# A two-layer sequence model on eight cores: the order of work between its layers

## The chip, the cores and the metric

The kernel runs on the eight cores of one Trainium2 chip. Every core runs the same program on its own share of the tokens, and no core talks to another. The metric is the device time of the slowest core in microseconds (us). Each core has five engines that work side by side: TensorE (PE, matrix products into eight accumulation banks), VectorE (DVE), ScalarE (ACT), GpSimd (POOL) and SyncE (SP, which issues transfers). An engine takes its own instructions in order; semaphores order them across engines.

## The reference

The input x has 32 sequences of 256 tokens with 128 channels (8192 tokens). Four residual steps follow, each closed by a layer norm over the channels:

```python
x = LN(x + scan(x))      # softplus deltas, cumulative decay, h = exp(Acum) * cumsum(Bshift); h@Wc + x@Wd
x = LN(x + chanmix(x))   # token shift, sigmoid(xr@Wr) * (relu(xk@Wk)**2 @ Wv)
x = LN(x + attn(x))      # q, k, v = sigmoid(4 * (BN(x@W) - 1)); out = (q*k) @ (v^T v per head) @ Wp + bp
x = LN(x + moe(x))       # 32 experts of 64, top 6 of 4 groups of 8, plus a shared block of 256; relu squared
```

BN is a batch norm over all 8192 tokens: each of the branches q, k and v needs the mean and the variance of x@W over the whole batch. The kernel gets these from the Gram matrix of x (128 x 128) and the sum of x over the tokens: for a centred weight row w the second moment is w G w, so the three products W G are multiplied by W elementwise and summed along the row.

## The kernel before, in words

**Layer 1** (first_layer) is the scan and the channel mixing. Every core does it for all 8192 tokens, in 16 chunks of 512, since the batch norm of layer 2 needs the Gram matrix of all of them; its own 1024 tokens come first. A planner function (steps) takes a list of pairs (a lag or a rule, and a function) and calls the functions of a step in the order of the list, so each engine's list is its order of work; a pair whose rule is ("part", 0, 5) runs once, at step 5. In y (L337) and y_early (L320) TensorE accumulates a chunk's output of the scan step in one bank: x@Wd, then constant rows (bias and the like: rows 96 to 99 of the stacked weights, the other 96 rows multiplied by zeros that GpSimd had set), then the state times Wc. GpSimd makes these weights at the start (L803 to L828): it centres them, splits them in a high and a low part, and counts its steps in the semaphore wst_ready, on which TensorE waits for 5 before its steps. center_bp (L689) subtracts the mean from the rows of the bias bp on VectorE; the result is used first in layer 2.

**Layer 2** (second_layer) runs on the core's own 1024 tokens, in two chunks c = 0, 1, each with two halves n of 256 tokens. Its order is written out by hand, per engine.
- TensorE: the three products W G with the mean as a 129th column, all in one bank (L1101); raw q and k of both chunks (L1106); turns of v (L1110); v^T v per batch (L1117); its product with Wp (L1123); O, the attention output, eight products (L1129, after s_qk and s_mp); four filler matmuls (L92, keep_clock); the turns of the normed x3, each behind a filler (L1138); per chunk a filler and the logits of the router (L1148), with the first two matmuls of up 0 between the chunks; and then the ups.
- VectorE: the branch columns (L1352 to L1369): a scaled gamma column, a copy of the means, the three products with their row sums, the square of the means (L1360), variance, then the factors; the copies of v (L1373), the masks (L1377), q times k (L1384); O plus the own tokens (L1395), variances (L1401), the squares of chunk 1 (L1412), the scaling to x3 of chunk 1 (L1418), the low part of x3 (L1421); and the router's choice (L881 to L925).
- ScalarE: high parts of the up weights in eight cuts (L1230, five early, three late), six sigmoids (L1238), copies, squares of chunk 0, x3 of chunk 0, copies of x3.
- GpSimd: two low parts of the up weights (L1293; low = raw minus rounded, in eight cuts of 288 columns); the power -0.5 of the variances (L1300); three lows; bp added to the own tokens of each chunk (L1306, the own adds); three lows; the four powers for the x3 norms (L1313); then squares of the ups.

The sums of the semaphore dv count VectorE's steps; at DV_END = 12 the sigmoids may start. The experts' weights are 18 blocks of 128 hidden units (16 routed, two shared). A block's up is three matmuls into one bank: high weights times high x (L1097), low weights times high x (L1098), high weights times low x (L1160). There are 36 ups (18 blocks, two chunks), the shared blocks first; 24 run before the router's weights are first needed, and TensorE then alternates ups with downs (L1181).

## Time and profile before

| | us |
|---|---|
| median of three timed runs | 213.62 |
| lowest, highest | 212.8, 215.51 |
| the profiled execution | 213.41 |
| its span on the slowest core (core 5) | 211.6 |
| spans of the eight cores | 209.1 to 211.6 |
| TensorE busy on that core | 197.9 (94%) |
| VectorE busy | 164.4 (78%) |
| ScalarE busy | 144.3 (68%) |
| GpSimd busy | 123.1 (58%) |

The span runs from the first to the last instruction of a core; the execution's own time is 1.8 us longer. Busy is the time in which an engine had an instruction under way; a stalled instruction counts as busy.

### The profile page before, as it was taken

Reading aid. Unit: us, or ns where it says so; the run is one execution under the profiler, and the core shown is the slowest. Engines: PE = TensorE matmul, PEld = TensorE weight load, DVE = VectorE, ACT = ScalarE, POOL = GpSimd, SP = SyncE. Lnnn points to the kernel's source line nnn. Section 1 sums busy time; section 2 is a strip of 40 time slices with the busy share of each in tenths; the row PEclk is TensorE's granted clock in tenths of the full one; section 3 lists DMA queues with packets and bytes.
Section 4 is the critical chain, followed back from the end, with each engine's and each line's share of the span. In section 5 each row is a group of like instructions: output and inputs, shape, how many; then the busy total and the mean of one; then the engine's idle time right before and its main releaser. Section 6 shows DMA issues by size and latency. Waiting matters only on the chain. (4 is left out here: it accounts for less than half of the span.)

```text
span 211.6 us, 3985 instructions; the slowest of 8 cores (209.1 to 211.6 us)
## 1 busy us (share of the span) xinstructions
PE 197.9 (94%) x1195; PEld 146.1 (69%) x1195; DVE 164.4 (78%) x451; ACT 144.3 (68%) x431; POOL 123.1 (58%) x153
## 2 busy tenths in 40 slices
PE   7979999989999989999999988999999899999990
PEld 6545677867889979899977864878886445554450
DVE  1287669899999999999989955767997554888844
ACT  3274899886989979899986858777997823330200
POOL 7273044697985999777775447855999121231202
PEclk9996999999999999999999999999999999999997
DMA  5998932340140002400000000000000169999101
GB/s 127 281 322 252 350 125 64 85 74 5 28 109 16 2 0 53 101 0 3 0 2 3 2 0 2 3 0 2 0 0 3 25 163 211 211 211 196 32 24 50
DMA packets 9620, 16.58 MB, mean 78 GB/s; under 512 B 1786, under 2 KB 5854, under 8 KB 8958
## 3 DMA queue, kind: packets, MB, share of 16 engines
q1 hardware_dynamic: 9088, 15.80, 29.0%
q0 software_dynamic: 112, 0.39, 1.1%
q8 instruction: 10, 0.16, 0.3%
q10 hardware_dynamic: 398, 0.12, 0.3%
q14 instruction: 12, 0.10, 0.1%
HBM read 13.69 MB, written 0.66 MB: 68 GB/s over the span
## 5 line engine op out<-in xcount | busy, mean ns | idle before, releaser
L1319 POOL TENSOR_TENSOR relu_sq<-relu 128x512 f32<-128x512 f32 x23 | 24.6, 1088 | 23.6 <-ACT relu L1263 23.5
L1263 ACT ACTIVATE relu<-bank 128x512 f32<-128x512 f32 x36 | 20.6, 598 | 15.3 <-PE bank L1160 15.0
L521 ACT ACTIVATE x_tok<-bank,rstd 128x128 f32<-128x128 f32 x64 | 18.2, 368 | 4.4 <-issue 3.7
L384 PE MATMUL bank<-squares,k_sq 128*128 128x128 f32 x128 | 18.0, 283 | 2.1 <-DVE k_sq L669 1.7
L134 POOL TENSOR_TENSOR norm_rstd<-norm_var_eps,norm_power 128x4 f32<-128x4 f32 x16 | 18.5, 1153 | 2.0
L797 POOL TENSOR_TENSOR diff<-x_ch_sb 128x512 f32<-128x512 f32 x16 | 18.7, 1172 | 1.2 <-ACT x_ch_sb L527 1.2
L149 ACT ACTIVATE x_tok<-z,norm_rstd 128x128 f32<-128x128 f32 x54 | 17.4, 407 | 1.9 <-POOL norm_rstd L134 1.9
L791 POOL TENSOR_TENSOR rstd<-var_eps,power 128x4 f32<-128x4 f32 x16 | 17.7, 1107 | 1.3
L404 PEld LDWEIGHTS bank<-x_tok 128*128 128x128 f32 x112 | 14.5, 191 | 5.3 <-issue 5.3
L384 PEld LDWEIGHTS bank<-squares,k_sq 128*128 128x128 f32 x128 | 15.5, 191 | 3.7 <-DVE k_sq L669 3.4
L788 POOL TENSOR_SCALAR var_eps<-square_sum 128x4 f32<-128x4 f32 x16 | 3.6, 225 | 24.6 <-ACT square_unused L513 24.6
L1097 PE MATMUL bank<-x_hi,up_hi 128*128 128x512 f32 x36 | 17.9, 496 | 0.0
L513 ACT ACTIVATE square_unused<-bank 128x128 bf16<-128x128 f32 x64 | 17.2, 308 | 0.6 <-PE bank L333 0.6
L317 PE MATMUL bank<-wd_centered,x_ch 128*128 128x128 f32 x128 | 17.3, 278 | 0.1
L375 PEld LDWEIGHTS bank<-squares,xr 128*128 128x128 f32 x128 | 15.9, 192 | 1.9 <-issue 1.6
L375 PE MATMUL bank<-squares,xr 128*128 128x128 f32 x128 | 16.9, 275 | 0.0
L317 PEld LDWEIGHTS bank<-wd_centered,x_ch 128*128 128x128 f32 x128 | 15.6, 192 | 1.8 <-issue 1.2
L661 DVE SCALAR_TENSOR_TENSOR xk<-diff,channel_columns,x_ch_sb 128x512 f32<-128x512 f32 x16 | 13.7, 858 | 3.9 <-POOL diff L797 3.7
L369 PE MATMUL bank<-xk,squares 128*128 128x512 f32 x32 | 16.4, 595 | 0.0
L513 ACT ACTIVATION_READ_ACCUMULATOR square_unused<-bank 128x1 f32 x64 | 15.4, 242 | 0.0
L404 PE MATMUL bank<-x_tok 128*128 128x129 f32 x112 | 14.8, 276 | 0.0
L682 DVE SCALAR_TENSOR_TENSOR z<-z,x_tok 128x512 f32<-128x512 f32 x16 | 14.1, 879 | 0.5
(229 smaller groups left out, 511.9 us busy)
## 6 DMA issues: line engine op xcount, KB each, us to landing
weights_wide<-combine_rows SPq DMA_DIRECT2D x10, 512.0 KB, 14.3
x_ch<-in_xT SPq DMA_DIRECT2D x3, 1024.0 KB, 12.5
h_stacked<-h_hi SPq DMA_DIRECT2D x24, 64.0 KB, 2.0
up_raw<-in_up SPq DMA_DIRECT2D x1, 1152.0 KB, 18.1
dn<-in_dn SPq DMA_DIRECT2D x1, 1152.0 KB, 20.4
x_ch<-in_xT SPq DMA_DIRECT2D x2, 512.0 KB, 6.9
h_stacked<-h_lo SPq DMA_DIRECT2D x12, 64.0 KB, 2.0
out<-up_raw SPq DMA_DIRECT2D x4, 128.0 KB, 1.9
```

The lines of the kernel that those rows point to most:

```text
L134: pool.tensor_tensor(self.rstd[par][:, :], self.ve[par][:, :], self.power[:, :], ALU.pow).then_inc(self.rstd_done, 1)
L317: last = e.matmul(Y[p][:, k * P:(k + 1) * P], xT[:, c * CH + k * P:c * CH + (k + 1) * P], wd[:, :], start=(k == 0), stop=False, skip_group ...
L375: last = e.matmul(RP[:, k * P:(k + 1) * P], xr[p][:, k * P:(k + 1) * P], sq("W_r"), start=True, stop=True)
L384: last = e.matmul(VP[:, k * P:(k + 1) * P], k2[p][:, k * P:(k + 1) * P], sq("W_v"), start=True, stop=True)
L404: last = e.matmul(GP[:, 0:D + 1], normed(c)[:, k, 0:D], normed(c)[:, k, :], start=(c == 0 and k == 0), stop=(c == NCH - 1 and k == TT - 1) ...
L513: e.activation(junk[:, k, :], Y[p][:, k * P:(k + 1) * P], ACT.Square, accum_out=ss[p][:, k:k + 1]).then_inc(s_ss, 1)
L521: e.activation(x1k[c % 3][:, k, :], Y[p][:, k * P:(k + 1) * P], ACT.Copy, scale=rstd1[p][:, k:k + 1]).then_inc(normed1, 1)
L791: e.tensor_tensor(rstd1[p][:, :], ve1[p][:, :], power[:, :], ALU.pow).then_inc(s_rstd1, 1)
L797: e.tensor_tensor(bv(diff[p][:, :]), x1T[p][:, :, 1:T + 1], x1T[p][:, :, 0:T], ALU.subtract).then_inc(s_diff, 1)
L1097: e.matmul(U[g % 3][:, :], m["up_hi"][:, j, :], xh[c][:, :], start=True, stop=False, skip_group_check=True)
L1263: e.activation(r[g % NR][:, :], U[g % 3][:, :], ACT.Relu).then_inc(s_r, 1)
L1319: e.tensor_tensor(h2[g % NH][:, :], r[g % NR][:, :], r[g % NR][:, :], ALU.mult).then_inc(s_h2, 1)
```

## The change

Seven edits, in both layers:
- The constant rows of y: a new tile wc_constant_rows_wide repeats the four constant rows four times along the columns, so that one matmul of 4 rows by 512 columns takes the place of four of 100 rows by 128. GpSimd makes it with one copy after the stacked weights (wst_ready is then 6), and TensorE waits for 6. The memset of the zero rows goes.
- center_bp goes from the start of VectorE's step 5 to the end of its step 11.
- The branch sums: three matmuls of one column give the means first, and the three products W G go to three banks, each with its own signal. VectorE takes the square of the means before the products, and each product when its bank is done. Raw q of both chunks comes before raw k, and k waits until VectorE has read the products, which stand in k's banks.
- O goes to four banks, one for each half, and each add of own tokens waits for its half.
- GpSimd: the two own adds first, then the power, lows 0 to 2, a wait for q times k of both chunks, lows 3 to 5, the four powers for x3, lows 6 and 7.
- The cuts of the up weights are taken in another order: the cut with the shared blocks first; each up waits for the highs and lows that it reads.
- Four fillers ahead of chunk 1's turns and two ahead of the logits go, and the low matmul of up 0 follows the logits of chunk 1.

```diff
         wst_part = z[2][0:STK, 0, :]
+        wconst = sb("wc_constant_rows_wide", [STK, CH], F32R)
         n2 = Norm2(ctx, nc)
...
-                for k in range(TT):
-                    last = e.matmul(Y[p][:, k * P:(k + 1) * P], hs[:, 0:P], wst[:, :], start=False, stop=False, skip_group_check=True)
-                last.then_inc(rows_mm, 1)
+                e.matmul(Y[p][:, :], hs[3 * HID:STK, 0:P], wconst[3 * HID:STK, :], start=False, stop=False,
+                         skip_group_check=True).then_inc(rows_mm, 1)
                 e.wait_ge(s_h, c // 2 + 1)
...
             delta_pre(2)
-            e.wait_ge(wst_ready, 5)
+            e.wait_ge(wst_ready, 6)
             e.wait_ge(wc4_ready, 3)
-            e.wait_ge(h_ones_set, 2)
+            e.wait_ge(h_ones_set, 1)
             e.wait_ge(edges_set, EDGES)
...
             steps([
-                (("scan", 4), decay_b), (("part", 2, 3), h_low), (("part", 0, 5), center_bp),
+                (("scan", 4), decay_b), (("part", 2, 3), h_low), 
                 (("scan", 5), decay_sums), (3, square_k), (2, mix), (4, stats2), (("part", 0, 20), center_late),
...
                 (("part", 4, 2), soft_sum), (3, gate), (("part", 3, 1), soft_sum),
-                (("scan", 3), state_sums), (3, residual)
+                (("scan", 3), state_sums), (3, residual), (("part", 0, 11), center_bp)
             ])
...
             e.memset(hs[3 * HID:STK, :].bitcast(F32), 1.0).then_inc(h_ones_set, 1)
-            e.memset(hs[0:3 * HID, 0:P].bitcast(F32), 0.0).then_inc(h_ones_set, 1)
-            e.wait_ge(h_ones_set, 2)
+            e.wait_ge(h_ones_set, 1)
             e.memset(power[:, :], -0.5).then_inc(n2.power_set, 1)
...
             e.tensor_tensor(wst[:, :], wst_raw[:, :], wst_part, ALU.subtract).then_inc(wst_ready, 1)
+            e.wait_ge(wst_ready, 5)
+            e.tensor_copy(wconst[3 * HID:STK, :].rearrange("p (k c) -> p k c", k=TT),
+                          wst[3 * HID:STK, :].bitcast(F32).rearrange("p (k c) -> p k c", k=1).broadcast_to([STK - 3 * HID, TT, P])
+                          ).then_inc(wst_ready, 1)
+            e.wait_ge(wst_ready, 6)
             e.tensor_copy(m["identb"][:, :], sq("ident")).then_inc(ident_cast, 1)
...
         VP, QP, KP, ST, GW = bank[0:2], [bank[6], bank[2]], bank[3:5], bank[5], bank[7]
-        VT, GM, MP, OP, X3, LG = VP, [GW, ST], VP, QP, KP, QP
+        VT, GM, MP, X3, LG = VP, [GW, ST], VP, KP, QP
+        OP, WG = [QP[0], GW, QP[1], ST], [GW, KP[0], KP[1]]
         U, C, O, TK = [VP[0], VP[1], KP[0]], [KP[1], ST], QP, [GW, GW, GW, VP[1]]
...
         of = out.rearrange("b t c -> (b t) c")
-        DV_END = 12
-        NW, HI_EARLY, LO_EARLY = 8, 5, 2
+        DV_END, PRODUCTS = 12, 6
+        NW, HI_EARLY, LO_FIRST, LO_SECOND = 8, 5, 3, 6
         WW = NB * P // NW
         w_hi, w_lo = sem("weights_hi"), sem("weights_lo")
-        cut = lambda n, j: m[n][:, :, :].rearrange("p a b -> p (a b)")[:, j * WW:(j + 1) * WW]
+        cut = lambda n, i: m[n][:, :, :].rearrange("p a b -> p (a b)")[:, (i - 1) % NW * WW:((i - 1) % NW + 1) * WW]
+        cuts_for = lambda j: 1 if j * P // WW == NW - 1 else min(NW, (j * P + P - 1) // WW + 2)
...
                 e.matmul(U[g % 3][:, :], m["up_hi"][:, j, :], xh[c][:, :], start=True, stop=False, skip_group_check=True)
+
+            def up_rest(g):
+                c, j = BLOCKS[g]
+                if c == 0:
+                    e.wait_ge(w_lo, cuts_for(j))
                 e.matmul(U[g % 3][:, :], m["up_lo"][:, j, :], xh[c][:, :], start=False, stop=False, skip_group_check=True)
...
             for b in range(3):
-                last = e.matmul(ST[:, b * (P + 1):(b + 1) * (P + 1)], m["wct"][:, b, :], m["gram"][:, :], start=(b == 0),
-                                stop=True, skip_group_check=True)
+                last = e.matmul(ST[:, b:b + 1], m["wct"][:, b, :], m["gram"][:, P:P + 1], start=(b == 0), stop=True,
+                                skip_group_check=True)
             last.then_inc(sums_mm, 1)
-            for c in range(OCH):
-                for w, bank in (("Wq", QP), ("Wk", KP)):
+            for b in range(3):
+                e.matmul(WG[b][:, 0:P], m["wct"][:, b, :], m["gram"][:, 0:P], start=True, stop=True).then_inc(sums_mm, 1)
+            for w, bank in (("Wq", QP), ("Wk", KP)):
+                for c in range(OCH):
+                    if w == "Wk":
+                        e.wait_ge(dv, PRODUCTS)
                     e.matmul(bank[c][:, :], sq(w), m["x2T"][:, c * CH:(c + 1) * CH], start=True, stop=True).then_inc(raw_mm, 1)
...
                 e.wait_ge(s_mp, c + 1)
-                for k in range(TT):
-                    last = e.matmul(OP[c][:, k * P:(k + 1) * P], qk[c][:, k * P:(k + 1) * P], mp[c][:, k // 2, :], start=True,
-                                    stop=True)
-                last.then_inc(o_mm, 1)
+                for n in (OCH * c, OCH * c + 1):
+                    for k in half(n)[1]:
+                        last = e.matmul(OP[n][:, k * P:(k + 1) * P], qk[c][:, k * P:(k + 1) * P], mp[c][:, k // 2, :],
+                                        start=True, stop=True)
+                    last.then_inc(o_mm, 1)
             keep_clock(e, sq("ident"), m["x2T"][:, 0:CH], VP[0], WARM3)
...
                 for k in range(TT):
-                    keep_clock(e, m["up_hi"][:, 0, :], m["up_hi"][:, 0:TT, :].rearrange("p a c -> p (a c)"), VP[1], 1)
+                    if c == 0:
+                        keep_clock(e, m["up_hi"][:, 0, :], m["up_hi"][:, 0:TT, :].rearrange("p a c -> p (a c)"), VP[1], 1)
                     e.wait_ge(normed3[c], k + 1)
...
                 if c:
-                    e.wait_ge(w_lo, NW)
                     e.wait_ge(s_xh, 1)
                     up_high(0)
-                keep_clock(e, m["up_hi"][:, 0, :], m["up_hi"][:, 0:TT, :].rearrange("p a c -> p (a c)"), VP[1], 1)
                 e.wait_ge(s_x3, c + 1)
...
                 c, j = BLOCKS[g]
-                if c == 0:
-                    e.wait_ge(w_lo, (j * P + P - 1) // WW + 1)
                 if g > 0:
                     need(e, s_r, g - 2)
+                    if c == 0:
+                        e.wait_ge(w_hi, cuts_for(j))
                     up_high(g)
+                up_rest(g)
                 if g % NB == 0:
...
             e.wait_ge(dv, DV_END)
-            for n, (c, bank, dst, done, b) in enumerate(((0, VP, v, s_v, 2), (1, VP, v, s_v, 2), (0, QP, q, s_q, 0),
-                                                         (0, KP, k_, s_k, 1), (1, QP, q, s_q, 0), (1, KP, k_, s_k, 1))):
-                need(e, raw_mm, n - OCH + 1)
+            for raws, c, bank, dst, done, b in ((0, 0, VP, v, s_v, 2), (0, 1, VP, v, s_v, 2), (1, 0, QP, q, s_q, 0),
+                                                (3, 0, KP, k_, s_k, 1), (3, 1, QP, q, s_q, 0), (4, 1, KP, k_, s_k, 1)):
+                need(e, raw_mm, raws)
                 e.activation(dst[c][:, :], bank[c][:, :], ACT.Sigmoid, bias=aux[:, 3 + b:4 + b], scale=aux[:, b:b + 1]).then_inc(done, 1)
...
             e.memset(power[:, :], -0.5).then_inc(power_set, 1)
-            for j in range(LO_EARLY):
-                weights_low(j)
+            for c in range(OCH):
+                own = m["tok"][:, c * TT:(c + 1) * TT, 0:D]
+                e.tensor_tensor(own, own, m["bp_cen"][:, :].rearrange("p (a c) -> p a c", a=1).broadcast_to([P, TT, D]),
+                                ALU.add).then_inc(own_ready, 1)
             e.wait_ge(power_set, 1)
...
             e.wait_ge(dv, DV_END)
-            for j in range(LO_EARLY, HI_EARLY):
+            for j in range(LO_FIRST):
                 weights_low(j)
-            for c in range(OCH):
-                own = m["tok"][:, c * TT:(c + 1) * TT, 0:D]
-                e.tensor_tensor(own, own, m["bp_cen"][:, :].rearrange("p (a c) -> p a c", a=1).broadcast_to([P, TT, D]),
-                                ALU.add).then_inc(own_ready, 1)
-            for j in range(HI_EARLY, NW):
+            e.wait_ge(s_qk, OCH)
+            for j in range(LO_FIRST, LO_SECOND):
                 weights_low(j)
...
                 e.tensor_tensor(rstd[c][:, ts], ve[c][:, ts], power[:, 0:HT], ALU.pow).then_inc(s_rstd, 1)
+            for j in range(LO_SECOND, NW):
+                weights_low(j)
...
-            SW = ST[:, 0:3 * (P + 1)].rearrange("p (b c) -> p b c", b=3)
             free(e.tensor_scalar(st[:, 6, :], gam[:, 1, :], -V_TH, 4.0, ALU.add, ALU.mult))
             e.wait_ge(sums_mm, 1)
-            free(e.tensor_copy(st[:, 0, :], SW[:, :, P]))
+            free(e.tensor_copy(st[:, 0, :], ST[:, 0:3]))
+            e.wait_ge(dv, n[0])
+            free(e.tensor_tensor(st[:, 2, :], st[:, 0, :], st[:, 0, :], ALU.mult))
             for b in range(3):
-                free(e.scalar_tensor_tensor(out=prod[:, b, :], in0=SW[:, b, 0:P], scalar=1.0, in1=m["wrows"][:, b, :],
+                e.wait_ge(sums_mm, b + 2)
+                free(e.scalar_tensor_tensor(out=prod[:, b, :], in0=WG[b][:, 0:P], scalar=1.0, in1=m["wrows"][:, b, :],
                                             op0=ALU.mult, op1=ALU.mult, accum_out=st[:, 1, b:b + 1]))
-
-            e.wait_ge(dv, 2)
-            done(e.tensor_tensor(st[:, 2, :], st[:, 0, :], st[:, 0, :], ALU.mult))
+            assert n[0] == PRODUCTS
+            e.wait_ge(dv, PRODUCTS)
             done(e.scalar_tensor_tensor(out=st[:, 3, :], in0=st[:, 2, :], scalar=-1.0, in1=st[:, 1, :], op0=ALU.mult, op1=ALU.add))
...
                 e.wait_ge(own_ready, c + 1)
-                e.wait_ge(o_mm, c + 1)
-                e.tensor_tensor(z[c][:, ts, :], tv(OP[c][:, :])[:, ts, :], m["tok"][:, c * TT:(c + 1) * TT, 0:D][:, ts, :],
+                e.wait_ge(o_mm, n + 1)
+                e.tensor_tensor(z[c][:, ts, :], tv(OP[n][:, :])[:, ts, :], m["tok"][:, c * TT:(c + 1) * TT, 0:D][:, ts, :],
                                 ALU.add).then_inc(s_zz, 1)
```

## Rows read from the trace of the kernel before

**Rows 1.** The list of cores: span, mean granted clock of TensorE.

```profile
core 4: 210.6 us, clock 0.998
...
core 5: 211.6 us, clock 0.984
```

**Rows 2.** Chain of waits, core 5, from 115 us: start, us, what.

```profile
125.20 0.92 PE bank L1101 x6
...
126.30 0.63 DVE w_gram_w L1356 x6
...
134.87 2.02 PE bank L1129 x16
...
141.56 0.23 PE bank L92
...
203.43 1.74 PE bank L1193 x8
```

**Rows 3.** VectorE and GpSimd in layer 1, core 5: start, us, instruction, idle before.

```profile
45.17 0.15 DVE L694 TENSOR_SCALAR late_means<-late_means 128x1 f32<-128x1 f32 x1
...
45.36 0.79 DVE L696 TENSOR_SCALAR bp_cen_rows<-bp_rows,late_means 128x128 f32<-128x128 f32 x1
...
44.36 1.70 POOL L777 TENSOR_TENSOR b_shift<-b_bar,exp_neg 128x512 f32<-128x512 f32 x1
...
70.12 1.75 DVE L661 SCALAR_TENSOR_TENSOR xk<-diff,channel_columns,x_ch_sb 128x512 f32<-128x512 f32 x1 [0.17 <-POOL diff L797]
...
70.05 1.28 POOL L777 TENSOR_TENSOR b_shift<-b_bar,exp_neg 128x512 f32<-128x512 f32 x1
```

**Rows 4.** VectorE's list before the router, core 5.

```profile
140.44 0.48 DVE L1418 TENSOR_SCALAR weights_wide<-weights_wide,rstd 128x128 f32<-128x128 f32 x2 [0.18 <-POOL rstd L1313]
...
142.72 0.69 DVE L1421 TENSOR_TENSOR x_lo<-bank,x_hi 128x512 fp32r<-128x512 f32 x1 [0.69 <-ACT x_hi L1253]
```

**Rows 5.** GpSimd and VectorE in the gap, core 5.

```profile
125.70 1.55 POOL L1293 TENSOR_TENSOR up_lo<-up_raw,up_hi 128x288 fp32r<-128x288 f32 x2 [0.44 <-ACT up_hi L1230]
...
127.81 0.85 POOL L1300 TENSOR_TENSOR bn_columns<-bn_columns,power 128x3 f32<-128x3 f32 x1 [0.57 <-DVE bn_columns L1362]
...
137.57 2.83 POOL L1313 TENSOR_TENSOR rstd<-var_eps,power 128x2 f32<-128x2 f32 x4 [0.62 <-DVE var_eps L1401]
...
125.38 0.17 DVE L1352 TENSOR_SCALAR bn_columns<-channel_columns 128x3 f32<-128x3 f32 x1
...
126.85 0.42 DVE L1360 TENSOR_TENSOR bn_columns<-bn_columns 128x3 f32<-128x3 f32 x1
```

**Rows 6.** Line 1306, core 5: ns min/median/max, first and last start.

```profile
L1306 POOL TENSOR_TENSOR x_own_tok<-x_own_tok,bp_cen_rows x2: 1188/1415/1642, 131.5 to 132.6; 128x512 f32<-128x512 f32 x2
```

**Rows 7.** VectorE's second product of q and k, core 5.

```profile
133.87 0.92 DVE L1384 TENSOR_TENSOR weights_wide<-weights_wide 128x512 f32<-128x512 f32 x1
```

**Rows 8.** TensorE at step 5, core 4.

```profile
45.68 1.16 PE L384 MATMUL bank<-squares,k_sq 128*128 128x128 f32 x8 [0.61 <-DVE k_sq L669]
```

**Rows 9.** TensorE at the first y, core 5.

```profile
14.36 0.64 PE L303 MATMUL bank<-x_ch,w_delta_b 128*32 128x256 f32 x8 [0.43 <-POOL wc_stacked L828]
...
14.93 0.67 PE L324 MATMUL bank<-wc_stacked,h_stacked 100*128 100x128 f32 x4
```

**Rows 10.** Stretches, core 5: PE PEld DVE ACT POOL busy, PEclk, DMA share, GB/s.

```profile
17.00:19.00 2.00, 2.00 (x10) 1.06 (x9) 2.00 (x4) 1.15 (x8) 0.47 (x1) 0.58 0.88 304
...
125.00:145.00 20.00, 19.00 (x106) 13.94 (x107) 11.91 (x46) 14.79 (x36) 13.04 (x16) 1.00 0.00 1
```

**Rows 11.** TensorE after the first y: core 5, then core 4.

```profile
17.11 1.93 PE L92 MATMUL bank<-ones_scan 128*128 128x256 f32 x4
...
18.97 2.77 PE L303 MATMUL bank<-x_ch,w_delta_b 128*32 128x256 f32 x32
...
17.65 1.13 PE L92 MATMUL bank<-ones_scan 128*128 128x256 f32 x4
...
18.71 1.93 PE L303 MATMUL bank<-x_ch,w_delta_b 128*32 128x256 f32 x32
```

## The prediction, made before the changed kernel was run

> **What bounds the kernel now.** I read the list of cores, then the chain of waits of the slowest core, then each engine's own list of instructions in the gap between the layers, and last the first 20 us. The profiled execution took 213.41 us, 0.21 under the median of 213.62; the sum is made against 213.41. The slowest core's span is 211.6 [rows 1], so 1.8 us lie outside every span and no edit touches them. In the chain the reader sees that from 134.87 to 205.17 the work that ends last is TensorE's nearly without a break [rows 2]. The ups start at 144.5, so a shift of their start should reach the end one to one. Ahead of 134.87 the chain changes engine at nearly every step: means, products, a GpSimd power, sigmoids, turns, masks, O. There one late engine shifts everything.
>
> **Locks between VectorE and GpSimd.** This decides the forecast, so here is what the rows show first. L696, 128x128 from SBUF, took 0.79 and ended at 46.15, 0.09 after a GpSimd multiplication that had run since 44.36 [rows 3]; two such ops, with GpSimd on tiny powers, took 0.48 together [rows 4]. L1360, two SBUF inputs of 3 columns, took 0.42 and ended at 127.27, as a GpSimd low part did at 127.25 [rows 5]. The op with two inputs L661 took 1.75 from 70.12, behind a GpSimd op of 70.05 that followed at once on the one it had waited for [rows 3]. A 3-column op with nothing on GpSimd took 0.17 at 125.38 [rows 5]. The one-element L694, though, took 0.15 in the same GpSimd op that held L696 [rows 3]. So a VectorE op that reads two SBUF tensors, or scales SBUF to SBUF, waits out a streaming GpSimd op; for a scaling of a few columns it is open.
>
> **The gap.** (1) *Own adds first.* Before, GpSimd starts with two lows at 125.70 to 127.25, and the power stands at 127.81 [rows 5]. Now the two own adds stand there, the first from about 125.25. One took 1.19 at the least [rows 6], so they run to 126.45 and 127.65. VectorE's first op (3 columns, 125.38) is the open case. If held, it ends at 126.5; the copy of the means and the square of the mean follow, and the square, of the kind that was held before, meets the second add and waits to 127.7. The three products stand behind it now (0.21 each between starts, as the chain's 0.63 for the three pairs shows [rows 2]) and end at 128.35, two ops of 0.2 follow, and the power starts near 128.9: +1.05. If it is free, the square gets in ahead of the second add's end or between the two adds, and the power moves by +0.2. I take held: three columns are more than the one that escaped and the op is of L696's kind. The means-first order itself I cost at nothing: the six pieces of the three matmuls took 0.92 with the hand-over [rows 2], and the products still follow them.
>
> By the Trainium skill, SBUF — State Buffer, section Who interferes with whom, whoever issues first has the shared port pair for the whole instruction, and VectorE: DVE Perf Modes, section Mode 2×_2P, lets an op with one tensor input take both ports where its count is even, or odd and equal on both sides; the three columns would be held and the one element not. By that the term is +1.05; by the one-element row alone it is +0.2.
>
> (2) *O in halves, lows behind q·k.* Sixteen pieces of O took 2.02 [rows 2]; a quarter of them less ahead of the first add is −0.5. But the first root now stands behind lows 3 to 5 on GpSimd, which wait for the second q·k. That ended at 134.79 [rows 7]; +1.05, less 0.2 as no GpSimd op holds it now (0.69 for this size at 142.72 against 0.92 [rows 7, 4]), gives 135.6. Three lows of 0.78 (1.55 for two [rows 5]) end at 137.95, against the first root's 137.57 [rows 5]: +0.4. In the free case the lows end at 137.1 and O gives 137.25: −0.3. Cover: ScalarE's squares and the other adds lie beside this.
>
> (3) *Lows 6 and 7 right after the fourth root.* The four roots take 2.83 [rows 5]; then VectorE scales the last two x3 tiles, 0.48 for both, and ends 0.52 after the roots [rows 4, 5]. Now GpSimd goes on with low 6 at the very moment its semaphore frees VectorE, as at 70.05, where GpSimd was the earlier by 0.07. Low 6 holds one tile 0.8, low 7 may hold the next: both by 1.15, only the first by about 0.45, none by 0. I take 1.15, since nothing separates the two lows.
>
> (4) *Fillers out, the logits nearer.* Before, the last scaled tile was there at 140.92 [rows 4], yet its turn ended at 141.56 because of the fillers in the queue, and one more of 0.23 followed [rows 2]. Without the four −0.4; without the two ahead of the logits −0.46. Up 0's low matmul moved behind the logits leaves PE's sum as it is. No up waits for lows 6 and 7: the ups begin with the shared blocks, whose cut is now the first.
>
> Gap: +0.4 +1.15 −0.4 −0.46 = +0.7 (held, both tiles). Held and only one tile: 0.0. Free and both tiles: −0.3 +1.15 −0.86 = 0.0. Free and none: −0.3 −0.86 = −1.2.
>
> **Layer 1.** Centering bp at step 5 stalled VectorE for a whole GpSimd op, and TensorE stood 0.61 before L384 behind it [rows 8]. At step 11's end GpSimd is on a tiny power, so of 0.79 some 0.25 remain: −0.5 if VectorE still sets the pace there, 0 if TensorE does; bound −0.8 to 0. I take −0.5. The row matmuls of the first y cost 0.67 for four [rows 9]; one of 512 columns should cost 0.23 as the fillers do: −0.2 to −0.4 per chunk on TensorE, but from the third chunk on VectorE sets the pace, so −0.45. Against it TensorE waits for one more GpSimd copy; it stood 0.43 for the constants already [rows 9], and the copy with its hand-over is 0.7 to 1.0, of which x's arrival hides a part on most cores. Net −0.5 to +0.4, taken 0; the memset of the zeros that goes (before the constants) is in it.
>
> **The sum.** +0.7 −0.5 +0 = +0.2 on 213.41: 213.6. That is, the savings are given back by two lock waits, to a time that can't be told from before.
>
> **The rivals.** *One of the two bites*: 0.0 in the gap, −0.5 in layer 1: 212.9 (with no tile held at all −0.46 in the gap: 212.5). For it: low 7 or a free three-column op as above. *Neither*: −1.2 −0.5 = −1.7: 211.7. For it: the root's tiny ops held nothing, and a VectorE op that is there first gets in ahead of GpSimd. *The clock falls* (slower side). At 17 to 19 us the slowest core's granted clock was 0.58 [rows 10], near half speed (1.2 of 2.4 GHz), after two idles (the second 0.43 [rows 9]), and it paid 0.80 on four fillers and 0.84 on 32 matmuls against core 4 at the same instructions [rows 11]: 1.64. In the gap the clock stood at 1.00 with 19.00 of 20 us busy [rows 10]. With six fillers gone and waits on the lows and x3, TensorE idles some 0.5 to 1 us around the turns and logits; if its clock falls there, the ups open at half speed and +1.6 comes on top of the forecast: 215.2. It decides once the granted clock of 140 to 146 is below 1. Against it: the idle 1.00 of those 20 us left the clock at full. *Not as described*: the one-matmul rows could leave the early wait for the constants unhidden, all +0.4: 214.0, inside the range.
>
> **How the numbers follow.** Forecast 0.40, one wait 0.27, neither 0.18, clock 0.12, early wait 0.03. The predicted time is the likeliest case's, 213.6. The early clock drop of core 5 may or may not come in the runs after; core 5 ends 1.0 after core 4 [rows 1], most of it from there, which widens the lower side. Range 211.4 to 215.2: about half of "neither" below, half of "clock" above, and the rest inside. What a measurement of this kernel can tell from no change is about 2%, 4.3 us, and no case reaches it: faster 0.03, same 0.94, slower 0.03.
>
> **What would show it.** The three-column op at 125.4 with 1.0 instead of 0.17 and the power near 128.9: step 1 right; the power before 128.2: wrong. The first root at 0.4 after 137.57 and right behind a low: step 2. The last two scaled tiles at 0.8 to 1 each, ending with the lows: step 3. TensorE's turns of the second chunk each starting as its tile ends, and the logits without fillers: step 4. L696 at 0.25 and no idle of TensorE before the sixth L384: layer 1. A granted clock below 1 between 140 and 146: the slower rival. The prediction is wrong if the ups start more than 1 us earlier or later than 144.5 with the clock at full, or if they do not and the end moves all the same.

## The result, and the profile after

The changed kernel takes 219.33 us (median of four runs, 217.8 to 220.84) against 214.39: a ratio of 1.0266, 95% interval [1.0215, 1.0316]. That is slower by a clear margin and above the range of the prediction. Medians of the experiments below are those of their fast runs, and the profiled execution of k_oldy (218.35) is a slow one, so its clock falls stay out of the counts. The list of cores (span, mean granted clock of TensorE) says where to look:

```profile
core 3: 210.5 us, clock 0.996
...
core 5: 219.0 us, clock 0.961
...
core 7: 213.6 us, clock 0.975
```

Core 3 is as fast as the cores were before [rows 1]; core 5 is 8.5 us behind it, at a lower clock. So there are two questions: what the change did to a core that kept its clock, and why others lost it.

**A core that kept its clock.** VectorE and GpSimd in the gap of core 3 (start, duration, instruction):

```profile
123.66 1.04 DVE L1368 TENSOR_SCALAR bn_columns<-channel_columns 128x3 f32<-128x3 f32 x1
...
124.80 1.04 DVE L1372 TENSOR_TENSOR bn_columns<-bn_columns 128x3 f32<-128x3 f32 x1
...
139.04 1.56 DVE L1436 TENSOR_SCALAR weights_wide<-weights_wide,rstd 128x128 f32<-128x128 f32 x2 [0.18 <-POOL rstd L1328]
...
123.50 2.32 POOL L1314 TENSOR_TENSOR x_own_tok<-x_own_tok,bp_cen_rows 128x512 f32<-128x512 f32 x2
...
127.02 0.86 POOL L1318 TENSOR_TENSOR bn_columns<-bn_columns,power 128x3 f32<-128x3 f32 x1 [1.20 <-DVE bn_columns L1380]
...
136.25 2.75 POOL L1328 TENSOR_TENSOR rstd<-var_eps,power 128x2 f32<-128x2 f32 x4
138.97 1.54 POOL L1309 TENSOR_TENSOR up_lo<-up_raw,up_hi 128x288 fp32r<-128x288 f32 x2
```

The three-column op takes 1.04 instead of 0.17, the square of the means 1.04 instead of 0.42 [rows 5]: each waits out one own add. The last two x3 tiles take 1.56 instead of 0.48 [rows 4] and end at 140.60, just after lows 6 and 7 at 140.51. TensorE in the gap, core 3 changed and then core 5 before (start of layer 2, the last turns, the second up):

```profile
123.48 0.80 PE L1112 MATMUL bank<-gram,wqkv_centered_ch 128*128 128x1 f32 x6 [0.66 <-PEq L157]
...
139.90 0.33 PE L1155 MATMUL bank<-squares,weights_wide 128*128 128x128 f32 x1 [0.66 <-DVE weights_wide L1436]
140.66 0.33 PE L1155 MATMUL bank<-squares,weights_wide 128*128 128x128 f32 x1 [0.43 <-DVE weights_wide L1436]
...
143.30 0.39 PE L1103 MATMUL bank<-x_hi,up_hi 128*128 128x512 f32 x1
```

```profile
125.20 0.91 PE L1101 MATMUL bank<-gram,wqkv_centered_ch 128*128 128x129 f32 x6 [0.66 <-PEq L157]
...
144.35 0.40 PE L1097 MATMUL bank<-x_hi,up_hi 128*128 128x512 f32 x1
```

The gap, from the first matmul of layer 2 to the first of the second up, is 19.82 now and 19.15 before: +0.67. TensorE stands 0.66 and 0.43 before the last two turns, where the fillers used to be.

**The core that lost its clock.** TensorE on core 5, and its stretches (PE, PEld, DVE, ACT and POOL busy, granted clock, DMA share, GB/s):

```profile
16.47 0.64 PE L304 MATMUL bank<-x_ch,w_delta_b 128*32 128x256 f32 x8 [1.69 <-POOL wc_constant_rows_wide L829]
...
17.69 2.46 PE L333 MATMUL bank<-wc_tall_centered,scan_h 32*128 32x128 f32 x8
20.08 2.08 PE L92 MATMUL bank<-ones_scan 128*128 128x256 f32 x4
22.08 3.00 PE L304 MATMUL bank<-x_ch,w_delta_b 128*32 128x256 f32 x32
...
145.21 0.33 PE L1155 MATMUL bank<-squares,weights_wide 128*128 128x128 f32 x1 [0.65 <-DVE weights_wide L1436]
145.96 0.33 PE L1155 MATMUL bank<-squares,weights_wide 128*128 128x128 f32 x1 [0.42 <-DVE weights_wide L1436]
...
147.31 1.75 PE L1163 MATMUL bank<-gate_T,x_ch 128*128 128x32 f32 x8
```

```profile
17.50:24.30 6.80, 6.59 (x37) 4.09 (x40) 3.94 (x8) 2.28 (x12) 1.24 (x2) 0.50 0.72 237
24.30:147.20 122.90, 116.76 (x855) 95.93 (x848) 107.96 (x286) 103.50 (x347) 83.46 (x103) 1.00 0.15 39
147.20:154.00 6.80, 6.80 (x21) 5.63 (x21) 5.03 (x32) 3.02 (x8) 1.69 (x2) 0.50 0.00 1
```

Twice the granted clock is at half (1.2 instead of 2.4 GHz): after TensorE stood 1.69 for the wide constant rows, and after it stood for the two late tiles. The 8.5 us divide by starts of the same instructions on cores 5 and 3: 2.7 up to the first state matmuls (L333), 2.6 from there to layer 2, 1.3 in the gap, 1.9 in the ups behind it. The first 2.7 are a late start and not clock, which is full until 17.4. GpSimd's first op on the weights waits for its transfer 2.4 longer on core 5 than on core 4, in this order:

```profile
9.94 0.45 POOL L808 TENSOR_TENSOR wd_plus_identity<-squares 128x128 f32<-128x128 f32 x1 [5.43 <-DMA squares<-in_squares]
...
7.52 0.46 POOL L808 TENSOR_TENSOR wd_plus_identity<-squares 128x128 f32<-128x128 f32 x1 [3.01 <-DMA squares<-in_squares]
```

The wide copy, 0.76 at the end of the same chain of GpSimd ops, makes TensorE's wait longer still.

A third place shows on core 0. SyncE and GpSimd issue transfers, and TensorE's sixth y (L346) waits for one; core 0 with the change, then the same issues of core 0 before:

```profile
34.40 2.12 SPq L291 DMA_DIRECT2D h_stacked<-h_hi  x2
...
39.12 0.60 SPq L291 DMA_DIRECT2D h_stacked<-h_hi  x1
...
38.83 0.75 POOL L837 DMA_DIRECT2D expert_select<-in_select  x1
...
44.88 0.66 PE L346 MATMUL bank<-wc_stacked,h_stacked 100*128 100x128 f32 x4 [1.81 <-DMA h_stacked<-h_hi]
45.38 2.38 PE L92 MATMUL bank<-x_ch,squares 128*128 128x512 f32 x4
```

```profile
34.35 1.23 SPq L290 DMA_DIRECT2D h_stacked<-h_hi  x2
...
38.18 0.59 SPq L290 DMA_DIRECT2D h_stacked<-h_hi  x1
...
38.79 0.75 POOL L833 DMA_DIRECT2D expert_select<-in_select  x1
```

Before, the last copy of the scan state was issued by 38.77, just ahead of the 384 KB load of the expert selection at 38.79. With the change one issue of SyncE takes 0.9 longer, the last copy comes at 39.12, behind the load, and TensorE stands 1.81; then its clock falls too (2.38 for L92, where core 3 took 1.50). Cores 1, 2, 3 and 6 stand 1.14 to 1.86 at this y without a fall, and their layer 1 is 0.5 to 1.3 longer for it.

**Four stages.** In every kernel of this study the same four stretches can be read from TensorE's list, in us on a core that keeps its clock and meets no late copy: to the first L333; from there to layer 2; the gap; from the second up to the end. The names are those of the experiments in the next section.

| kernel | to first state matmul, median of cores | layer 1 | gap | rest | time against before, [95% interval] |
|---|---|---|---|---|---|
| before | 15.6 | 107.7 | 19.13 | 67.3 | 1 |
| changed | 15.5 | 108.0 | 19.83 | 67.3 | 1.0266 [1.0215, 1.0316] |
| k_fill | 15.7 | 108.1 | 20.31 | 67.3 | 1.0143 [1.0101, 1.0184] |
| k_oldy | 15.7 | 108.0 | 19.82 | 67.3 | 1.0116 [1.0059, 1.0172] |
| k_gpold | 16.1 | 108.0 | 17.94 | 67.2 | 1.0051 [1.0014, 1.0088] |
| b_nofill | 15.8 | 107.8 | 18.42 | 67.3 | 0.9963 [0.9924, 1.0001] |
| k_own | 15.8 | 108.0 | 19.05 | 67.3 | 1.0260 [1.0180, 1.0339] |
| k_sel | 15.8 | 107.9 | 19.83 | 67.3 | 1.0267 [1.0199, 1.0335] |
| k_all | 16.1 | 108.0 | 17.93 | 67.2 | 0.9964 [0.9917, 1.0012] |
| k_all_c5 | 15.7 | 107.8 | 17.92 | 67.3 | 0.9942 [0.9902, 0.9983] |
| k_tiles | 15.8 | 108.0 | 18.83 | 67.2 | 1.0127 [1.0077, 1.0176] |
| k_newy | 16.4 | 107.7 | 17.94 | 67.3 | 1.0040 [1.0001, 1.0078] |
| k_best | 15.8 | 107.7 | 17.93 | 67.3 | 0.9935 [0.9900, 0.9969] |
| k_late | 16.0 | 107.7 | 17.95 | 67.3 | 1.0031 [0.9991, 1.0071] |

Cores that keep their clock agree to 0.04 us in the gap, so it can be read to a few hundredths from one profile. (Of k_own one core alone kept it.) What the whole time does beyond these four sums is clock, late copies and late starts of single cores.

### The profile page after: what moved, and what is told of

The parts are those of the page before. It is cut to its first block and busy times, and to the rows that moved or that the text cites. A ratio compares the mean times of both kernels' runs of the same rounds, so it can differ in the third digit from the quotient of the medians.

```text
span 219.0 us, 3960 instructions; the slowest of 8 cores (210.5 to 219.0 us)
## 1 busy us (share of the span) xinstructions
PE 201.8 (92%) x1183; PEld 148.5 (68%) x1183; DVE 165.7 (76%) x451; ACT 144.3 (66%) x431; POOL 122.4 (56%) x153
## 5 line engine op out<-in xcount | busy, mean ns | idle before, releaser
L1103 PE MATMUL bank<-x_hi,up_hi 128*128 128x512 f32 x36 | 18.8, 522 | 0.0
L149 ACT ACTIVATE x_tok<-z,norm_rstd 128x128 f32<-128x128 f32 x54 | 17.3, 403 | 1.9 <-POOL norm_rstd L134 1.9
L791 POOL TENSOR_TENSOR rstd<-var_eps,power 128x4 f32<-128x4 f32 x16 | 17.1, 1070 | 1.3
L384 PEld LDWEIGHTS bank<-squares,k_sq 128*128 128x128 f32 x128 | 15.6, 191 | 3.2 <-DVE k_sq L669 2.9
L318 PE MATMUL bank<-wd_centered,x_ch 128*128 128x128 f32 x128 | 17.3, 278 | 0.1
L375 PE MATMUL bank<-squares,xr 128*128 128x128 f32 x128 | 16.9, 275 | 0.0
L318 PEld LDWEIGHTS bank<-wd_centered,x_ch 128*128 128x128 f32 x128 | 15.5, 192 | 1.8 <-issue 1.2
L369 PE MATMUL bank<-xk,squares 128*128 128x512 f32 x32 | 16.4, 595 | 0.0
L682 DVE SCALAR_TENSOR_TENSOR z<-z,x_tok 128x512 f32<-128x512 f32 x16 | 15.4, 963 | 0.5
L1109 PE MATMUL bank<-x_hi,up_lo 128*128 128x512 f32 x36 | 15.3, 424 | 0.0
```

The lines of the kernel that those rows point to most:

```text
L318: last = e.matmul(Y[p][:, k * P:(k + 1) * P], xT[:, c * CH + k * P:c * CH + (k + 1) * P], wd[:, :], start=(k == 0), stop=False, skip_group ...
L375: last = e.matmul(RP[:, k * P:(k + 1) * P], xr[p][:, k * P:(k + 1) * P], sq("W_r"), start=True, stop=True)
L384: last = e.matmul(VP[:, k * P:(k + 1) * P], k2[p][:, k * P:(k + 1) * P], sq("W_v"), start=True, stop=True)
L1103: e.matmul(U[g % 3][:, :], m["up_hi"][:, j, :], xh[c][:, :], start=True, stop=False, skip_group_check=True)
L1109: e.matmul(U[g % 3][:, :], m["up_lo"][:, j, :], xh[c][:, :], start=False, stop=False, skip_group_check=True)
```

## The experiments

Theory A was that the clock falls where the change thins TensorE's stream; theory B that the lock waits explain the time and the falls are those that the kernel before had too. Edits are against the changed kernel where nothing else is said, and abridged: three dots stand for code left out, and plain words for the lines that they name.

**k_fill: the six fillers back.**

```diff
+                    keep_clock(...)          # each turn of chunk 1
+                keep_clock(...)              # ahead of each chunk's logits
```

> The changed kernel with its six fillers back: four ahead of the turns of chunk 1, two ahead of the logits; all else as changed. Theory A (TensorE's clock falls where the change thins its stream, and the thinned turns and logits are one such place): the granted clock is 1.00 on all eight cores from the turns to the first ups, the loss of about 3.4 us that the slowest core had there is gone, the falls in the first 30 us stay; the median comes to about 217, against 219.3. Theory B (the fillers do not matter to the clock; the late x3 tiles behind the low parts do): falls between the turns and the ups on one or two of eight cores as before, median 219.5, plus the 0.5 of the two fillers. On a core with no fall both give a span up to 0.9 longer than 210.5.

Measured 216.94 us. No core's clock falls in the gap or the first ups; core 5, for instance, from 124 to 150:

```profile
124.00:150.00 26.00, 24.90 (x134) 18.36 (x134) 18.92 (x76) 19.47 (x45) 16.48 (x20) 1.00 0.00 1
```

The gap is 0.48 longer, which fits the two logits' fillers (0.46 in the prediction), as no wait covers them. So fillers do prevent these falls, as theory A has it; five of eight cores still fall before 50 us.

**k_oldy: the constant rows of y as before.**

```diff
-                e.matmul(Y[p][:, :], hs[3 * HID:STK, 0:P], wconst[3 * HID:STK, :], ...)
+                for k in range(TT):
+                    last = e.matmul(Y[p][:, k * P:(k + 1) * P], hs[:, 0:P], wst[:, :], ...)
...
-            e.wait_ge(wst_ready, 6)
+            e.wait_ge(wst_ready, 5)
```

> The changed kernel with the constant rows of y as before: four matmuls of 100 rows, the zeros set at the start, no copy of the wide rows and no wait for it. Theory A (the later constants and the smaller matmul let the clock fall in the first 30 us): no granted clock below 1 between 12 and 30 us except on a core whose transfers come late; the idle time of TensorE before the first y is 0.5 or less instead of up to 1.69; the slowest core's 3.0 us from there go, median 216.5; the falls at the turns and logits stay. Theory B (the falls of the first 30 us are those that the kernel before had too): falls there as often as in the changed kernel, median 219.

Measured 216.25. No core waits for a copy of the scan state at the sixth y; one falls in the first 30 us; in the gap or the ups behind it four of eight fall, cores 4 to 7. The median lies 0.25 under theory A's 216.5, and the places are its places.

**k_gpold: GpSimd's order of before in the gap.**

```diff
             e.memset(power[:, :], -0.5).then_inc(power_set, 1)
-            for c in range(OCH):  own adds
+            for j in range(2):  weights_low(j)
             ... the power; DV_END ...
+            lows 2 to 4; own adds; lows 5 to 7
             the four roots
-            lows 6, 7
```

> The changed kernel with GpSimd's order of before: two lows, the power, three lows, the two own adds, three lows, the four roots. Lock theory: the three-column op takes 0.2 instead of 1.05, the power of the batch norm starts 1.0 earlier, the last two scaled tiles of x3 take 0.48 together instead of 1.56; on a core with no fall of the clock the first ups start 1.5 to 2.0 us earlier after the start of layer 2 (19.15 before, 19.82 with the change, about 18.1 here). If the falls at the turns come of the late tiles alone, none is left there and the median comes to 216 to 217; if they come of the missing fillers, they stay as often and the median is 218 to 219.

Measured 215.11, under the 216 to 217 that were expected. VectorE, GpSimd and TensorE on core 5:

```profile
123.91 0.17 DVE L1367 TENSOR_SCALAR bn_columns<-channel_columns 128x3 f32<-128x3 f32 x1
...
124.76 0.29 DVE L1371 TENSOR_TENSOR bn_columns<-bn_columns 128x3 f32<-128x3 f32 x1
...
138.41 0.48 DVE L1435 TENSOR_SCALAR weights_wide<-weights_wide,rstd 128x128 f32<-128x128 f32 x2 [0.18 <-POOL rstd L1329]
...
126.23 0.85 POOL L1316 TENSOR_TENSOR bn_columns<-bn_columns,power 128x3 f32<-128x3 f32 x1 [0.44 <-DVE bn_columns L1379]
...
141.66 0.40 PE L1103 MATMUL bank<-x_hi,up_hi 128*128 128x512 f32 x1
```

Both long holds are gone and the gap is 17.94: 1.89 under the changed kernel, 1.19 under the one before. No core falls in the gap although the fillers are out. So missing fillers alone don't make it fall.

**b_nofill: the kernel before without the six fillers.**

```diff
-                    keep_clock(...)          # each turn of chunk 1
-                keep_clock(...)              # ahead of each chunk's logits
```

> The kernel before with the six fillers taken out (four ahead of the turns of chunk 1, two ahead of the logits) and nothing else. Theory A (missing fillers let the clock fall): a granted clock below 1 between the turns and the first ups on some cores, slower than before by 1 to 3 us. Theory B (without the late tiles the clock holds): no fall there, and the time goes down by up to 0.9: 213.5 against 214.4.

Measured 212.72, ratio 0.9963: theory A's simple form falls here. No core's clock falls in the gap, and it is 0.71 shorter.

**k_own: only the own adds back behind the power.**

```diff
             e.memset(power[:, :], -0.5).then_inc(power_set, 1)
-            own adds
             ... the power; DV_END ...
+            own adds
             lows 0 to 2
```

> The changed kernel with only the two own adds moved: behind the batch norm's power and VectorE's last column step, ahead of the first three lows; lows 6 and 7 stay right behind the roots, the six fillers stay out. Lock theory: the three-column op 0.2 instead of 1.05, the square of the means 0.2 instead of 1.04, the power 1.0 to 1.2 earlier after the start of layer 2; the last two x3 tiles stay at 1.56; cores at full clock 1.0 shorter (211.3 to about 210.2). The theory that the clock falls at the turns where fillers are missing and the tiles are late: falls between the turns and the first ups stay, on two or three of eight cores, median about 218. Rival, that the falls there come of the waits earlier in the gap: none left, median 216.

Measured 218.6. On core 3 the gap is 19.05, 0.78 under the changed kernel. The tiles are still late there, and on core 6 the clock is at half behind the turns; it falls from the start of the gap onward on seven of eight cores:

```profile
140.25 1.56 DVE L1436 TENSOR_SCALAR weights_wide<-weights_wide,rstd 128x128 f32<-128x128 f32 x2 [0.18 <-POOL rstd L1328]
```

```profile
141.50:148.50 7.00, 7.00 (x23) 5.80 (x22) 4.99 (x34) 3.14 (x8) 1.81 (x2) 0.51 0.00 1
```

A gap shorter by 0.8 and no time gained: here the clock costs more than the lock.

**k_tiles: only the late tiles taken out.**

```diff
-        NW, HI_EARLY, LO_FIRST, LO_SECOND = 8, 5, 3, 6
+        NW, HI_EARLY, LO_FIRST, LO_SECOND = 8, 5, 5, 8
```

> The changed kernel with the low parts grouped otherwise on GpSimd: lows 0 to 4 behind VectorE's last column step, lows 5 to 7 behind the second product of q and k, none behind the four roots; the own adds stay first, the six fillers stay out. Theory (the clock falls between the turns and the first ups because the last two x3 tiles come 1.1 late while the fillers that bridged that are gone): the last two tiles take 0.48 together, no core falls there, cores at full clock 1.1 shorter (211.3 to 210.2), median 216 to 217; the falls up to 50 us stay. Rival (the fillers alone): two or more of eight cores fall there still, median 218.

Measured 216.46. The first op is still held by the own add, the last tiles no longer (core 2), and the clock is full on a core that fell in the first 25 us (core 1):

```profile
123.48 1.05 DVE L1368 TENSOR_SCALAR bn_columns<-channel_columns 128x3 f32<-128x3 f32 x1
...
138.87 0.48 DVE L1436 TENSOR_SCALAR weights_wide<-weights_wide,rstd 128x128 f32<-128x128 f32 x2 [0.18 <-POOL rstd L1328]
```

```profile
141.50:148.50 7.00, 6.88 (x42) 5.78 (x41) 4.66 (x14) 5.14 (x13) 2.47 (x4) 1.00 0.00 0
```

The gap is 18.83, 1.00 shorter, and no core falls in it. Over the profiled executions the count is plain: with late tiles and without fillers (changed, k_own, and k_sel below) 11 of 24 cores lost their clock behind the first turns; with either put right (before, k_fill, k_gpold, b_nofill, k_tiles, and k_all, k_all_c5, k_newy, k_best below) none of 72 did. For these falls it takes both. Three more of the 24 fell at 124 to 131 us, ahead of the turns, where neither the tiles nor the fillers can be the cause; that is not explained. (In k_late, below, no core's granted clock is under 0.99 from 124 to 150 us either.)

**k_sel: the load of the expert selection at step 9.**

```diff
-                (("part", 0, 5), load_select), (6, root2), ...
+                (("part", 0, 9), load_select), (6, root2), ...
```

> The changed kernel with one transfer moved: GpSimd's load of the expert selection (384 KB) at step 9 instead of step 5. Theory (SyncE's twelve copies of the scan state end later because an instruction fetch now falls among them, the last one then queues behind the 384 KB, and TensorE waits for it): SyncE's stall of about 0.9 stays, TensorE's wait of 0.3 to 2.0 at the sixth y (43 to 48 us) is gone on every core, and with it the falls of the clock at 45 to 49 us; cores at full clock 0.5 to 1 shorter, median 217 to 218.5. Rival (the copies themselves are late by the stall alone): a wait of 0.3 to 0.9 stays there.

Measured 219.14: the late copy is confirmed and the time is not. SyncE's long issue is there on core 6 and TensorE goes through the sixth y with no wait, as on every core:

```profile
35.33 1.24 SPq L291 DMA_DIRECT2D h_stacked<-h_lo  x1
...
42.47 0.64 PE L346 MATMUL bank<-wc_stacked,h_stacked 100*128 100x128 f32 x4
```

No core falls at 45 to 49 us. But five of eight fall in the gap, which sets the slowest core anyway. Removing one of three places gains nothing while the other two are there.

**k_all: old rows and GpSimd's old order; k_all_c5: besides, bp centred at step 5 again.**

```diff
+                (("part", 0, 5), center_bp),
...
-                (3, residual), (("part", 0, 11), center_bp)
+                (3, residual)
```

> The changed kernel with the old constant rows of y and with GpSimd's old order in the gap; the fillers stay out, means first, O in halves and the bias centred at step 11 stay. If the causes add up: cores at full clock 208.3 (208.8 with the old GpSimd order alone, less 0.5 for the rows), no wait for the scan state's copies, no falls at the turns, only the early falls that the kernel before has too; median 212.0 to 212.5 against 213.5.

> The kernel of the run before this one with the centring of bp back at VectorE's step 5. If moving it brought the 0.5 that the prediction took, this is 0.5 slower; if the stall only went to step 12, where VectorE has no slack (0.85 of idle TensorE there against 0.61 at step 5), this is 0.2 faster: median 211.8 to 212.3.

Measured 212.6 (0.9964) and 212.17 (0.9942 [0.9902, 0.9983]). In k_all no core falls in the gap, and cores with no fall take 207.9 to 209.6, where 208.3 was expected; two cores still stand 0.24 and 0.50 for the copies. The causes overlap on the slowest of eight cores: by the ratios the two edits bring 6.5 us together, and 3.2 (k_oldy) and 4.6 (k_gpold) alone. Layer 1 takes 107.8 with the centring at step 5 and 108.0 at step 11: the move cost 0.2 to 0.3.

**k_newy and k_best: the moved load, with the new and with the old constant rows.** Both have GpSimd's old order in the gap and bp centred at step 5.

> The changed kernel with its new constant rows kept, GpSimd's old order in the gap, bp centred at step 5, and the load of the expert selection at step 9; fillers out. It differs from the best run so far (212.17) by the new rows and the moved load. If the new rows cost only by the collision of the copies with the load: 208.6 on cores at full clock or 0.2 to 0.4 less, median 212. If the later constants cost by themselves (TensorE idle for up to 1.7 before the first y, and falls of the clock at 17 to 25 us): two or three of eight cores fall there, median 213 to 214.

> The best run so far (old rows, GpSimd's old order in the gap, bp centred at step 5, fillers out) with the load of the expert selection at step 9 instead of 5. The copies met the load on one core of eight there and TensorE did not wait, so the same time is expected: 212.2, within 0.5; slower only if the load at 61 us meets the next copies.

Measured 214.76 (1.0040) and 212.28 (0.9935 [0.9900, 0.9969]). The two differ by the rows alone: 2.5 us. On cores at full clock layer 1 takes 107.7 in both, so the saved matmuls bring nothing there. With the new rows six of eight cores fall in the first 30 us, with the old ones two.

**k_late: k_best with the wait of the new rows, and the old matmuls.**

```diff
-            e.wait_ge(wst_ready, 5)
+            e.wait_ge(wst_ready, 6)
...
+            e.tensor_copy(wconst[3 * HID:STK, :] ...).then_inc(wst_ready, 1)   # read by nothing
```

> The best version (old rows, GpSimd's old order in the gap, bp centred at step 5, selection loaded at step 9) with only the lateness of the new rows put in: GpSimd makes the wide copy of the constant rows, which nothing reads, and TensorE waits for it; the four matmuls of 100 rows stay. Theory (TensorE's idle time before the first y makes the clock fall): idles of 1.2 to 1.8 for the copy on several cores, falls at 17 to 25 us on those, median 214.5 as with the new rows; the instruction fetch stays where it was in the kernel before, ahead of SyncE's copies. Rival (the small matmul of four rows lets the clock fall): hardly a fall, median 212.3 to 212.8.

Measured 215.31, ratio 1.0031 [0.9991, 1.0071] against 0.9935 for k_best. Core 2, and core 5 of k_newy to compare:

```profile
15.03 0.64 PE L304 MATMUL bank<-x_ch,w_delta_b 128*32 128x256 f32 x8 [1.10 <-POOL wc_constant_rows_wide L831]
15.60 0.66 PE L325 MATMUL bank<-wc_stacked,h_stacked 100*128 100x128 f32 x4
...
20.30 3.64 PE L304 MATMUL bank<-x_ch,w_delta_b 128*32 128x256 f32 x32
```

```profile
15.11 0.64 PE L304 MATMUL bank<-x_ch,w_delta_b 128*32 128x256 f32 x8 [1.30 <-POOL wc_constant_rows_wide L829]
...
20.05 3.64 PE L304 MATMUL bank<-x_ch,w_delta_b 128*32 128x256 f32 x32
```

The fall follows the wait, not the small matmul: the three cores that fell here stood 0.97, 1.10 and 1.40 for the copy, the other five 0.50 or less, and 32 matmuls took 3.64 on core 2 instead of 1.93 [rows 11].

Over all profiles of kernels with the copy (64 cores), 16 stood 1.10 to 1.81 for it and every one fell at 16.9 to 19.1 us; of the other 48, five did. A long wait is not needed for a fall here: in five kernels without the copy (before, b_nofill, k_all, k_all_c5, k_best) no core stood over 0.85 for the constants, and 10 of 40 fell before 20 us.

Cores 4 to 7 of k_late had a clock of 0.81 in later stretches too, which no other profile shows, so the 1.0031 may not be all of the wait. On cores 0 to 3 alone the slowest core's median span is 212.4, against 210.0 in k_best and 211.4 for the kernel before beside either: 2.4 us for the wait.

SyncE's long issue is on none of the cores of k_late, though the copy is there, and on all eight of the changed kernel: it goes with the matmuls taken from TensorE, though not with them alone, as four of the 24 cores of k_oldy, k_all and k_all_c5 have one too (0.98 to 1.40 instead of 0.6).

## Why the prediction was wrong

**The gap's sum was right to 0.05 us, in part by luck.** The forecast said +0.7, and it is +0.70 in the stage table. The step on the own adds: both ops held, the power 3.54 after the start of layer 2 (127.02 on core 3) against 2.61 [rows 2, 5], +0.93 where +1.05 was said. By the Trainium skill, VectorE: DVE Perf Modes, section Mode 2×_2P, an op with one tensor input can take both ports where its count is odd and the same on both sides; the 1.04 of the three columns agrees. The step on O and the lows: the first root came 12.77 after that start against 12.37, +0.40, as said. The step on lows 6 and 7: both tiles held, and from the first root to the last tile it is 4.35 on core 3 against 3.35 [rows 4, 5], +1.00 for the 1.15 that was said. The step on the fillers: from the last tile to the second up 2.70 against 3.43, −0.73 for −0.86. These two misses cancel. The rival "neither" had −1.2; k_gpold, where GpSimd's old order takes the holds away, comes to −1.19.

**The step on the clock failed.** As the prediction put it: "if its clock falls there, the ups open at half speed and +1.6 comes on top of the forecast", at a chance of 0.12. The place was right, the size and the chance were not. The price came from one fall of the kernel before, on core 5, with the clock at half for 3.4 us from 17.3; here it is at half for 6.8 us on cores 5 and 7, and the gap and the ups behind it lost 3.2 on each. (Falls of 3.4 us in k_own, on cores 2 and 5, cost 1.8 and 1.6.) And the chance was weighed as for one core, while the time is that of the slowest of eight: 11 of 24 cores fell behind the turns where fillers were out and tiles late. The prediction had both halves, the tiles 1.15 late in step 3 and the fillers gone in step 4, and priced the missing fillers only as a gain. Its reason against the rival, that 1.00 of idle in the 20 us before left the clock full [rows 10], did not carry over: with the change TensorE idles 2.06 of 19.90 us on core 3, which keeps its clock, and 1.96 of 18.30 on core 7, which loses it.

**The step on layer 1 failed in sign and in size.** "The row matmuls ... Net −0.5 to +0.4, taken 0" was a price in TensorE time alone; the wait it adds makes the clock fall (k_late), and the rows cost 2.5 us of the median (k_newy against k_best). "At step 11's end ... −0.5" measured +0.3: the op itself is no longer held (0.29 instead of 0.79), but VectorE has no slack at step 12, so the 0.70 that the centring's three ops take lands on TensorE, which stood 0.85 there on core 3:

```profile
86.94 1.16 PE L384 MATMUL bank<-squares,k_sq 128*128 128x128 f32 x8 [0.85 <-DVE k_sq L669]
```

At step 5 half of it had been hidden: 0.61 of idle for ops of 1.21.

**What the prediction has no term for:** the copies of the scan state that fall behind the expert selection. The trace of before would have shown it: a margin of 0.02 between two queues on core 0.

The 7 us from the changed kernel to the best one split, by the ratios, into about 4.6 for GpSimd's order in the gap (1.0266 to 1.0051), and some 2.5 for the constant rows, the centring and the moved load (1.0051 to 0.9935). The split hangs on the order: with the rows taken out first they bring 3.2 (1.0266 to 1.0116), and GpSimd's order behind them another 3.3 (to 0.9964).

## What to carry to other kernels

A filler matmul is paid for by what it bridges: before it goes, ask how late the thing behind it can come, and with many cores count the chance that any one of them falls. When instructions move between queues, list the pairs of transfers and ops that pass each other by a few hundredths, since these are the ones that swap. An op freed from a lock still costs its own time, and it should go where its engine has slack, not where the lock is absent.

## What the runs showed of the hardware

- Granted clock at half after TensorE had stood only 1.0 to 1.8 us (k_late, k_newy, core 0 of the changed kernel), or 0.66 and 0.43 with small turns between (core 5). The same waits left other cores at full clock: cores 2 and 6 of the changed kernel stood 1.75 and 1.86 at the sixth y with no fall. Four of the falls in the gap (k_oldy, k_own, and two in k_sel) began at 124 to 131 us, ahead of the turns; what set those off stays open.
- The long issue of SyncE coincides with a transfer of 16 KB on the instruction queue. In the changed kernel's core 0, between 34.4 and 35.9 us:

```profile
q8 instruction: 1, 0.02, 3.9%
```

  Before, this transfer came at 30.0 us, ahead of SyncE's first copy, and the same stretch holds none. The first four y have twelve matmuls fewer, which may have put a later stretch of TensorE's code at this point; neither that nor that the fetch holds SyncE was tried by itself.
- A VectorE op of three columns can be held for most of a GpSimd op: on all eight cores of the changed kernel the scaling of three columns takes 1.04 or 1.05 against 0.17, and the square of the means 1.03 to 1.05 against 0.29 in k_gpold.
